# Routing scores with tokens on partitions, an earlier scatter, eight record buffers and a tail on VectorE

### What does this kernel compute?

```python
# x: (8, 512, 128) -> xf: (4096, 128); rw1: (128, 512), rw2: (512, 8); W1: (8, 128, 512), W2: (8, 512, 128)
h = _layernorm(x, axis=-1) * (1 + cb) + sb            # cb, sb, gb: one row for each sequence
score = jax.nn.relu(xf @ rw1 + rb1) @ rw2 + rb2       # xf is h, flattened
_, topi = jax.lax.top_k(score, 2)
gate = jax.nn.softmax(jnp.where(mask, score, -jnp.inf), axis=-1)
for e in range(8):
    y = jax.nn.relu(xf @ W1[e] + b1[e]) @ W2[e] + b2[e]
    out = out + gate[:, e:e + 1] * y
x = x + gb * out
```

### What was edited?

- The router's scores come out as tokens x experts: 16 matmuls with the hidden activations as the stationary side (8 columns each) for each sequence take the place of 4 with 512 columns, and the transposes and VectorE's pass over the 8 x 512 scores go.
- In the routing stage a group's slots are found one step earlier; the last group's too is found in this stage. GpSimd issues 4, 6 and 6 scatters ahead of its work for sequences 5, 6 and 7, and 24 behind them, where it was 8 ahead of sequence 7 and 32 behind it.
- There are 8 record and bias buffers (6 before). The biases of a tile come from SBUF; the two tables in DRAM aren't built at the start of attention any more (the gate's is stored in the preparation).
- x is stored and loaded back in 8 parts, one for each tile of the loop.
- In the tail VectorE does the add that GpSimd did.

```diff
-                bias_rows=nc.dram_tensor("bias_rows", (E, P, BIASES), F32, kind="Internal").ap(),
...
+            vec.wait_ge(gates_turned, 1)
+            nc.vector.tensor_copy(gates[:], bank[3][0:B, 0:D]).then_inc(gates_ready, 1)
...
-            pe.wait_ge(weights_lo, 3)
+            pe.wait_ge(weights_lo, 4)
+            pe.wait_ge(mod_step, 5)
+            nc.tensor.transpose(bank[3][0:B, 0:D], mod[:, GATE_B, :], ident[:]).then_inc(gates_turned, 1)
...
-                sp.dma_start(dram["bias_rows"][:, :, 0:D], dram["b2"].unsqueeze(1).to_broadcast([E, P, D])).then_inc(tables, 16)
-                sp.dma_start(dram["bias_rows"][:, :, D:BIASES].rearrange("e p k -> p e k"), keep["b1"][:]).then_inc(tables, 16)
-                sp.dma_start(dram["gate_rows"].rearrange("b d -> d b"), keep["mod"][:, GATE_B, :]).then_inc(tables, 16)
...
-        IN, W1S, OUT = 6, 4, 4
+        IN, W1S, OUT = 8, 4, 4
...
+        biases = sb("biases", [P, E, BIASES])
...
+        PER_STEP = [4, 6, 6]
...
-                sp.dma_start(bias_in[i % IN][:], dram["bias_rows"][bass.ds(e, 1), :, :].rearrange("a p n -> p (a n)")).then_inc(tile_in[i % IN], 16)
+                sp.dma_start(bias_in[i % IN][:], biases[:, bass.ds(e, 1), :].rearrange("p a n -> p (a n)")).then_inc(tile_in[i % IN], 16)
...
-                if i == 2:
-                    sp.wait_ge(ln["rows"], B)
-                    sp.dma_start(dram["rows"].rearrange("(n p) d -> p n d", p=P), x[:]).then_inc(rows_stored, 16)
-                if i == FULL_TILES + IN:
-                    sp.wait_ge(rows_stored, 16)
...
+                if 1 <= i <= B:
+                    b = i - 1
+                    sp.wait_ge(ln["rows"], b + 1)
+                    sp.dma_start(dram["rows"][b * S:(b + 1) * S, :].rearrange("(t p) d -> p t d", p=P), x[:, tiles_of(b), :]).then_inc(rows_stored, 16)
+                if FULL_TILES < i <= FULL_TILES + B:
+                    b = i - FULL_TILES - 1
+                    sp.wait_ge(rows_stored, B * 16)
...
             for b in range(LAG, B):
-                if b == B - 1:
-                    scatter_sequence(0)
+                if b > LAG + 2:
+                    scatters(PER_STEP[b - LAG - 3])
                 ln_rstd(nc, pool, keep, ln, b, tiles_of(b))
...
-            for b in range(1, EARLY):
-                scatter_sequence(b)
...
+            scatters(CHOICES * EARLY * NT - sum(PER_STEP))
...
-            for b in range(B):
-                pool.wait_ge(back[b], CHOICES * 16)
-                nc.gpsimd.tensor_tensor(acc[:, b, :], acc[:, b, :], f32(hT[:, b, 0, :]), ALU.add).then_inc(both, 1)
+                scatters(4 if i < 3 else 2)
...
-                nc.vector.tensor_scalar(scoresT[:], ps_score[0:E, :], keep["rb2"][:, 0:1], None, ALU.add).then_inc(scoreT_ready, 1)
-
-            def copy_scores(b):
-                vec.wait_ge(score_turned, b + 1)
-                nc.vector.tensor_copy(score[:, tiles_of(b), :],
-                                      ps_scoreT[:, 0:NT * E].rearrange("p (t e) -> p t e", t=NT)).then_inc(score_ready, 1)
+                nc.vector.tensor_tensor(score[:, tiles_of(b), :], ps_score[:, 0:NT * E].rearrange("p (t e) -> p t e", t=NT),
+                                        keep["rb2"][:].unsqueeze(1).to_broadcast([P, NT, E]), ALU.add).then_inc(score_ready, 1)
...
             for s in range(LAG, B + LAG + 1):
-                b = s - LAG - 1
-                if b >= 0:
-                    bias_scores(b)
+                g = group_ending(s - 3)
                 if s < B:
                     add_and_measure(nc, vec, keep, s, ps_turn[0][:])
+                    ln_rows(nc, vec, keep, ln, s, s)
+                if g is not None:
+                    find_slots(g)
                 if 0 <= s - 1 < B:
                     ln_split(vec, keep, ln, s - 1)
-                if b >= 0:
-                    copy_scores(b)
-                g = group_ending(s - 4)
-                if g is not None:
-                    find_slots(g)
-                if s < B:
-                    ln_rows(nc, vec, keep, ln, s, s)
+                if s - LAG < B:
+                    copy_scores(s - LAG)
                 if g == COUNTED[0]:
                     whole_tiles()
-                if b >= 0 and group_ending(b) is not None:
-                    pick(group_ending(b))
+                if group_ending(s - LAG) is not None:
+                    pick(group_ending(s - LAG))
...
-            for b in range(B + 1):
+            vec.wait_ge(rows_loaded, B * 16)
+            for b in range(B + 2):
                 if b < B:
...
+                    vec.wait_ge(back[b], CHOICES * 16)
+                    nc.vector.tensor_tensor(acc[:, b, :], acc[:, b, :], f32(hT[:, b, 0, :]), ALU.add).then_inc(both, 1)
+                if 0 <= b - 1 < B:
+                    vec.wait_ge(both, b)
...
+                if b >= 2:
+                    vec.wait_ge(gated, b - 1)
...
-                for t in range(NT):
-                    last = nc.tensor.transpose(ps_scoreT[:, t * E:(t + 1) * E], scoresT[:, t * P:(t + 1) * P], ident[0:E, 0:E])
-                last.then_inc(score_turned, 1)
...
-                wait(pe, scoreT_ready, b)
-                for f in range(FT):
-                    pe.wait_ge(rectified, b * FT + (f + 1))
-                    last = nc.tensor.matmul(ps_score[0:E, :], keep["rw2"][:, f, :], relu[b % 2][:, f, :], start=(f == 0),
-                                            stop=(f == FT - 1))
+                wait(pe, score_ready, b)
+                pe.wait_ge(rectified, b * FT + FT)
+                for t in range(NT):
+                    for f in range(FT):
+                        last = nc.tensor.matmul(ps_score[:, t * E:(t + 1) * E], relu[b % 2][:, f, t * P:(t + 1) * P], keep["rw2"][:, f, :],
+                                                start=(f == 0), stop=(f == FT - 1))
```

More of the change, by code:

```diff
@@ L120, in build @@
             rw1=sb("rw1_split", [P, 2, F], F32R),
-            rw2=sb("rw2_sb", [P, FT, E]), rb1=sb("rb1_sb", [P, FT]), rb2=sb("rb2_sb", [E, 1]),
+            rw2=sb("rw2_sb", [P, FT, E]), rb1=sb("rb1_sb", [P, FT]), rb2=sb("rb2_sb", [P, E]),
             b1=sb("b1_sb", [P, E, FT]),
@@ L233, in prepare @@
         rw1_raw = sb("rw1_raw", [P, F])
-        sign, size = sb("gate_sign", [P, 2, B]), sb("gate_size", [P, 2, B])
+        sign, size, gates = sb("gate_sign", [P, 2, B]), sb("gate_size", [P, 2, B]), sb("gates", [B, D])
         bank = [part.enter_context(nc.psum_tensor(f"prep_bank{i}", [P, 512], F32)) for i in range(8)]
@@ L243, in prepare @@
         staged = sem("first_staged")
+        gates_turned, gates_ready, gates_stored = sem("gates_turned"), sem("gates_ready"), sem("gates_stored")
         emptied = sem("emptied")
@@ L272, in _ @@
                 sp.dma_start(keep["rb1"][:], dram["rb1"].rearrange("(k p) -> p k", p=P)).then_inc(r_loaded, 16)
-                sp.dma_start(keep["rb2"][:], dram["rb2"].rearrange("(e a) -> e a", a=1)).then_inc(r_loaded, 16)
+                sp.dma_start(keep["rb2"][:], dram["rb2"].unsqueeze(0).to_broadcast([P, E])).then_inc(r_loaded, 16)
                 sp.dma_start(keep["b1"][:], dram["b1"].rearrange("e (k p) -> p e k", p=P)).then_inc(r_loaded, 16)
@@ L280, in _ @@
             sp.dma_start(f32(keep["h_in"][:]), f32(keep["hT"][:, 0])).then_inc(keep["h_loaded"], 16)
+            sp.wait_ge(gates_ready, 1)
+            sp.dma_start(dram["gate_rows"], gates[:]).then_inc(gates_stored, 16)
             sp.wait_ge(r_loaded, 5 * 16)
             sp.wait_ge(staged, 2 * 16)
+            sp.wait_ge(gates_stored, 16)
             sp.wait_ge(keep["h_loaded"], 16)
@@ L508, in attention @@
         cleared = sem("cleared")
-        filled, tables = sem("slots_filled"), sem("tables_stored")
+        filled = sem("slots_filled")
         piece, piece_split = sb("weight_piece", [P, 2, P]), sb("weight_split", [P, 2, 2, P], F32R)
@@ L589, in _ @@
             load_piece(0)
-            with nc.allow_non_contiguous_dma("tables of biases and gates"):
-                sp.dma_start(dram["bias_rows"][:, :, 0:D], dram["b2"].unsqueeze(1).to_broadcast([E, P, D])).then_inc(tables, 16)
-                sp.dma_start(dram["bias_rows"][:, :, D:BIASES].rearrange("e p k -> p e k"), keep["b1"][:]).then_inc(tables, 16)
-                sp.dma_start(dram["gate_rows"].rearrange("b d -> d b"), keep["mod"][:, GATE_B, :]).then_inc(tables, 16)
             def turn(i, b=None):
@@ L616, in _ @@
             sp.wait_ge(filled, (TURNS + 1) * 16)
-            sp.wait_ge(tables, 3 * 16)
             sp.wait_ge(piece_stored, TURNS * 16)
@@ L953, in mix_experts @@
             relu = [routing(f"relu{q}", [P, FT, S]) for q in (1, 0)][::-1]
-            scoresT = routing("scoresT", [E, S])
         def over_sequence(b):
@@ L969, in mix_experts @@
         ps_turn = [pb(f"ps_turn{q}") for q in range(2)]
-        ps_score, ps_ln, ps_scoreT = ps_y[0], ps_y[1], ps_turn[1]
+        ps_score, ps_ln, ps_place = ps_y[0], ps_y[1], ps_turn[1]
```

(142 more changed lines are left out.)

### What did one profiled run look like?

How to read it: one execution, slowest core, us unless ns; L and a number is a source line. 1 busy time by engine, 2 the same in 40 slices (tenths; PEclk the granted TensorE clock), 3 DMA queues, 4 the chain that set the end, 5 groups by cost and what they waited for, 6 DMA issues and landing times. The chain is left out here.

```text
span 1142.2 us, 26897 instructions
## 1 busy us (share of the span) xinstructions
PE 993.3 (87%) x6583; PEld 895.8 (78%) x6583; DVE 887.8 (78%) x2559; ACT 816.7 (72%) x2060; POOL 552.0 (48%) x841
## 2 busy tenths in 40 slices
PE   4449999999999999999999999999898467778870
PEld 4349999999999999999999999999544167767870
DVE  5738989898989898989898989898766445556655
ACT  2438888888888888888888888888645147656750
POOL 4224444444444445444544454445307737657674
PEclk9769999999999999999999999999989769989995
DMA  7274545454545454545455545543411286675636
GB/s 172 76 100 116 152 145 137 110 168 129 133 133 146 135 133 133 143 138 152 115 138 161 133 115 151 149 130 83 141 35 43 70 253 176 191 250 166 203 95 220
DMA packets 123269, 159.01 MB, mean 139 GB/s; under 512 B 21547, under 2 KB 76726, under 8 KB 123224
## 3 DMA queue, kind: packets, MB, share of 16 engines
q1 hardware_dynamic: 115416, 147.92, 46.8%
q0 software_dynamic: 4544, 8.47, 2.2%
q10 hardware_dynamic: 3264, 2.10, 0.7%
HBM read 48.89 MB, written 39.67 MB: 78 GB/s over the span
## 5 line engine op out<-in xcount | busy, mean ns | idle before, releaser
L627 POOL TENSOR_SCALAR probs<-probs,inv_sum 128x512 f32<-128x512 f32 (+3 forms) x512 | 268.0, 537 | 408.9 <-DVE inv_sum L750 408.9
L707 ACT ACTIVATE probs<-probs,neg_max 128x512 f32<-128x512 f32 (+3 forms) x512 | 285.2, 567 | 18.6 <-DVE neg_max L765 16.9
L765 DVE CUSTOM_DVE_ANT_0 probs<-ps_scores,mask 128x512 f32<-128x512 f32 (+3 forms) x512 | 238.2, 484 | 27.7 <-issue 13.5
L746 DVE TENSOR_TENSOR pt_lo<-ps_probsT,pt_hi 128x896 fp32r<-128x896 f32 (+1 forms) x256 | 207.8, 823 | 63.4 <-ACT pt_hi L686 59.9
L686 ACT ACTIVATE pt_hi<-ps_probsT 128x896 fp32r<-128x896 f32 (+1 forms) x256 | 166.7, 703 | 107.0 <-PE ps_probsT L861 107.0
L838 PE MATMUL ps_scores<-k_twice,q_both 128*128 128x256 f32 (+2 forms) x512 | 163.6, 330 | 15.3 <-issue 13.5
L92 PE MATMUL ps_out<-pt_hi,v_hi 128*128 128x256 f32 (+2 forms) x512 | 167.2, 327 | 2.3 <-DVE pt_lo L746 2.2
L93 PE MATMUL ps_out<-pt_lo,v_hi 128*128 128x256 f32 (+2 forms) x512 | 166.5, 325 | 0.0
L94 PE MATMUL ps_out<-pt_hi,v_lo 128*128 128x256 f32 (+2 forms) x512 | 166.5, 325 | 0.0
L861 PE MATMUL ps_probsT<-ident,probs 128*128 128x128 f32 x1280 | 160.8, 272 | 0.5 <-POOL probs L627 0.5
L839 PE MATMUL ps_scores<-k_pad,q_both 128*128 128x256 f32 (+2 forms) x512 | 161.2, 325 | 0.0
(11 more groups left out here) (203 smaller groups left out, 2249.5 us busy)
## 6 DMA issues: line engine op xcount, KB each, us to landing
k_twice<-k_hi SPq DMA_DIRECT2D x256, 128.0 KB, 2.3
hT<-split_weights SPq DMA_DIRECT2D x39, 512.0 KB, 3.8
slots<-empty_records SPq DMA_DIRECT2D x32, 520.0 KB, 3.2
w_in<-aw SPq DMA_DIRECT2D x64, 256.0 KB, 2.7
k_pad<-k_lo SPq DMA_DIRECT2D x128, 128.0 KB, 2.4
split_weights<-weight_split SPq DMA_DIRECT2D x32, 256.0 KB, 2.5
tile_in<-slots SPq DMA_DIRECT2D x39, 130.0 KB, 3.2
h_in<-hT SPq DMA_DIRECT2D x8, 512.0 KB, 2.9
```

What stands on the lines that cost most here:

```text
L627: nc.gpsimd.tensor_scalar(probs[u][:, at], probs[u][:, at], inv_sum[:, u, k:k + 1], 1.0, ALU.mult, ALU.mult).then_inc(normed, 1)
L707: nc.scalar.activation(probs[u][:, s_cols(qt)], probs[u][:, s_cols(qt)], ACT.Exp, bias=neg_max[:, u, k:k + 1], scale=-1.0, accum_out=row_s ...
L746: nc.vector.tensor_tensor(pt_lo[:, a:b], ps_pt[:, a:b], f32(pt_hi[:, a:b]), ALU.subtract).then_inc(pt_lo_done, 1)
L765: nc.vector.tensor_tensor_reduce(probs[u][:, s_cols(qt)], ps_s[k % 2][:, 0:WIDTH[qt]], mask[:, S - WIDTH[qt]:S], -SM_SCALE, HUGE, ALU.add, ...
```

### How fast was the old version?

| what | before |
| --- | --- |
| median of 3 runs | 1143.24 us (1141.36 to 1144.5) |
| the profiled execution | 1143.93 us, span 1142.2 us, granted clock 0.947 |
| PE busy | 993.3 us (87%) |
| DVE busy | 887.8 us (78%) |
| ACT busy | 816.7 us (72%) |
| POOL busy | 552.0 us (48%) |
| DMA queue 1 | 147.92 MB, 46.8% of 16 engines |

### Faster or slower?

Run time went down by 4.4%.

The changed kernel takes 1092.37 us (median of 4 runs, 1091.63 to 1094.47) against 1142.3 us for the kernel before (the median with a fourth run); the ratio is 0.9564 with a 95% interval of 0.9542 to 0.9586, so it is 50 us, 4.4%, faster. The profiled execution took 1091.63 us with a span of 1089.8 us.

A forecast was written before the change was run, and what follows sets the result against it. GpSimd was taken to set the pace once attention ends. Terms of minus 15, 6, 15 and 4 us, with under 1 us of added preparation, summed to minus 40, 39 booked: 1104 us, range 1088 to 1124.

The forecast's parts named there:

- the tile loop: Tiles after the GpSimd-bound ones: eight buffers bring about 4.6 us per tile to 3.9 to 4.0, with x's reload minus 15.
- the reload of x in parts: Tile loop: loading x back in parts should take its bubble away, counted within the loop's minus 15 us.
- The tables at the start of attention: Start of attention: the prediction has no term for the table transfers removed there.
- the moved preparation work: Preparation, ahead of attention: its extra transpose was to cost under 1 us.
- The early scatters: Routing stage: 16 scatters issued between layer-norm steps, so the early scatters end near 896 us instead of 911.2: minus 15.
- The scores on TensorE: Routing stage: no TensorE gain, 16 short matmuls costing about as much as 4 long; a shorter round trip to VectorE.
- The way that I named to the other side: Routing steps stretch by 3 us or more, DMA engines hold the loop at 4.6 us; ends near 1150; slower 0.03.
- From the last early scatter to the first answer: Stage of 26 us: splitting x's store and moving the last group's slots should leave about 20 us, minus 6.
- The GpSimd-bound tiles: The next ten tiles after the first answer: two answers and two record scatters, 5.1 us each, no change.
- The tail: After the tile loop: VectorE's passes alone, the last ending near 1135 instead of 1138.9 us, minus 4.

### Why was the prediction right, and which of its steps failed?

The time was forecast as 1104 us (1088 to 1124) and faster at 0.94; it is 1092.4. The direction and the range held, but the sum of 40 us was made of other sizes than the 52.4 us between the two spans, and that it came so near is luck in part: two terms were 24.6 us too small and two others 11.4 us too large.

- **The main cause, the tile loop: right mechanism, undersized.** I said that with six buffers a record load waits for answers that landed late, and that eight would bring the last tiles from 4.6 to 3.9 or 4.0 us, minus 15. The last 26 tiles took 121.1 us before and 96.9 after, 4.66 and 3.73 each: minus 24.2, the largest share of the result. With six buffers put back in the changed kernel the kernel was 24 us slower, and these tiles took 4.84 us each in the run that was profiled; eight buffers alone in the kernel before took 20 us off. I took the new pace too long by a fifth of a microsecond per tile, having seen GpSimd do one in 3.8 us with an idle moment in it; its round without waits is 3.54 us. I also credited the reload of x in parts: with eight buffers alone, and the reload in one piece, the 26 tiles took 98.9 us, so 2 us are left for it.
- **The tables at the start of attention: a missing term.** I expected the moved preparation work to cost under 1 us, which held (the first K copies were issued 0.2 us later), and gave the removed transfers no term at all. Attention ended 15.35 us earlier. With the three transfers put back, unread, it ended when it did before, and the kernel was 16 us slower. While they were under way the DMA engines moved 11 to 76 GB/s from 63 to 73 us, busy eight or nine tenths of most of that time. The K copies behind them, which TensorE's scores need, took 6.1 to 12.2 us to land instead of 2.4, and TensorE stood still for 13.5 us. The profile page of the kernel before has that idle time in its row of the score matmuls:

```profile
L838 PE MATMUL ps_scores<-k_twice,q_both 128*128 128x256 f32 (+2 forms) x512 | 163.6, 330 | 15.3 <-issue 13.5
```

I read the stage where the routing is and passed over it. With the gates' 4 KB table alone, which took 10.1 us to land, attention ended 6.9 us later. The Trainium skill, page "DMA: Bandwidth & Descriptors", "Rules for kernel authors", says that a last dimension that isn't contiguous becomes one descriptor per element; the traces fit, with 960 more packets under 512 B from 50 to 90 us for this table of 1024 elements, in a window that holds four K copies fewer. Its "Specifications" put the smallest transfer at line rate at 512 B; no run here varied the size of a piece alone.
- **The early scatters: half the size.** I said that 16 scatters ahead of the last layer-norm step would end the 40th 15 us earlier. It came 7.5 us earlier against the end of attention. The length of GpSimd's run was right (57 us forecast, 56.4 measured from the first to the 40th). The start was wrong: I took the steps ahead of it as unchanged, with the first scatter 24 us behind the end of attention, and it came at 31.5. Two things are behind these 7.4 us. GpSimd waited 13.5 us for the load of the feed-forward layer's biases; with the copy that needs it moved out of the way the first scatter came 2.6 us earlier, and the kernel ended 2 us earlier, which is within the noise. The rest is that the steps got longer. In that run the step from the layer norm of sequence 2 to that of 3 took 9.08 us, and the next 12.41, where both took 8.1 before: in the second VectorE spends 3.5 us on picking experts, which it now does in the same step as it takes the scores, and TensorE, which is busy for 28.1 of the 28.9 us from the end of attention to the first scatter, was granted 0.87 of full speed there (in the kernel before 1.00 in the stage's first 24 us). How much of the 5 us is the clock's was not tried. With the scatters in their old place the kernel was 8 us slower.
- **The scores on TensorE: right for the matmuls, not for the clock.** I expected no gain from 16 short matmuls in place of 4 long ones. At a granted clock of 1.00 the 16 took 3.71 us and the 4 took 3.60. But over the routing stage (end of attention to the 40th scatter) the granted clock was 0.77 against 0.88 before, and TensorE was busy 80.7 us against 73.8. The way that I named to the other side, routing steps longer by 3 us or more at a lower clock, came true only for steps ahead of the first scatter.
- **From the last early scatter to the first answer: oversized.** Minus 6 was forecast, minus 2.1 measured. The one-piece store of x had held up one load of weights, issued in 6.0 us; but the store in parts goes out beside each of the first tiles, whose loads of weights then followed each other by 3.6 to 4.6 us where it was 2.7 beside no store, and TensorE was granted 0.56 of full speed in this stretch, as it was before (0.57). No run took this step apart.
- **The GpSimd-bound tiles: right**, 55.5 and 56.0 us.
- **The tail: right.** Minus 4 forecast, minus 3.8 measured, of which 3.0 lie ahead of the end of VectorE's last pass. VectorE's passes took 1.75 us while GpSimd added and take 0.68 us alone. The Trainium skill, page "SBUF — State Buffer", "SBUF: two separate sides", calls the port pair of VectorE and GpSimd an exclusive lock that an instruction of VectorE with two SBUF inputs takes against a reading one of GpSimd; the two durations agree with that. No run changed the tail alone.

The parts undone one by one (24, 16 and 8 us) and the tail's 3.8 us in the trace add up to 52 us against the 50 measured. As each of the three is good to 4 or 5 us, this says only that the gains don't overlap by much.

### What carries over to other kernels?

Look at what shares a queue and the DMA engines with the first loads of a pipeline: 4 KB in 4-byte pieces delayed attention by 6.9 us, and one row with a single long idle time in a group that is otherwise tight points to such a place. When loads wait for buffers that are freed by a late store, more buffers are worth at most the difference between the loop's pace and the round of its busiest engine without waits (here 4.66 against 3.54 us; 3.73 was reached), and that round has to be read where the engine has no idle at all. Look at the next engine's round too: TensorE's was 3.51 us, so more speed on GpSimd alone would bring little. A step that comes one iteration earlier isn't earlier by a whole iteration if the work that feeds it has moved into the iterations before.

### What was not expected of the hardware?

A scattered store of 4 KB (1024 elements of 4 bytes) took 10.1 us to land, and with all three tables the DMA engines moved at most 76 GB/s for ten microseconds while busy for most of them. The routing stage with the short score matmuls had a lower granted clock than the one with the long ones. Busy time by stage, the kernel before and then the kernel after, columns as above (the granted clock is the third number from the end):

```profile
815.90:859.60 43.70, 40.74 (x171) 22.09 (x172) 26.02 (x110) 24.80 (x44) 7.01 (x34) 0.92 0.33 109
859.60:911.20 51.60, 33.02 (x125) 15.32 (x123) 28.74 (x132) 15.75 (x30) 39.42 (x40) 0.84 0.19 60
...
800.00:832.00 32.00, 30.49 (x180) 27.24 (x180) 17.11 (x77) 17.00 (x28) 5.21 (x33) 0.82 0.52 165
832.00:888.40 56.40, 50.22 (x275) 44.09 (x274) 33.29 (x159) 26.18 (x44) 41.70 (x43) 0.74 0.17 55
```

Idle time doesn't explain it, as TensorE was busy for more of the stage after than before. The same 16 matmuls took 3.71 us at a granted clock of 1.00 (2.4 GHz) or 5.39 us in a stretch where it was 0.66 on average. In the run with the late copy of the biases the four transposes that open a step took 1.09, 1.10 and 0.88 us right behind 16 short matmuls, the first two at a granted clock of 0.50 (1.2 GHz) though TensorE had stood still for no more than 0.4 us at a time since its first work of the stage; the kernel before takes 0.66 us for them, at 1.00, right behind its 4 long ones. Whether the shape of the matmuls is the reason was not tried.
